# A step loop rebuilt over groups: the next step's first products between the last outputs, a current in two halves, and a count ahead of the residual

**Profile.** One profiled execution on the slowest core, in us unless ns is written; L12 is line 12 of the kernel. 1 busy time (PEld: TensorE's weight loads), 2 busy tenths in 40 slices (PEclk: granted clock), 3 DMA queues, 4 the chain that ended last, 5 costly groups with the idle time before them and its releaser, 6 DMA issues.

```text
span 177.0 us, 4548 instructions
## 1 busy us (share of the span) xinstructions
PE 151.4 (86%) x1500; PEld 92.9 (52%) x1501; DVE 110.6 (62%) x362; ACT 77.2 (44%) x157; POOL 60.8 (34%) x160
## 2 busy tenths in 40 slices
PE   7999997858995799998979887999987987999970
PEld 5878764324662555555433574655523664655320
DVE  0571658974867668778418286587654545996651
ACT  3563531236762414436516335244652444434740
POOL 2990000040005885900500074777000348971000
PEclk9999999999999999999965999999999999999998
DMA  4910000000000000001000000000010000000003
GB/s 146 334 55 0 0 4 1 2 0 4 2 0 4 4 0 0 4 0 32 0 0 11 22 0 0 4 2 4 2 28 0 0 0 0 0 0 0 0 0 124
DMA packets 3020, 3.48 MB, mean 20 GB/s; under 512 B 505, under 2 KB 2361, under 8 KB 3002
## 3 DMA queue, kind: packets, MB, share of 16 engines
q1 hardware_dynamic: 2858, 3.00, 5.3%
q10 hardware_dynamic: 144, 0.25, 0.4%
HBM read 2.73 MB, written 0.53 MB: 18 GB/s over the span
## 4 chain that ended last, share of the span: by engine, by line
PE 56%; DVE 20%; issue 8%; POOL 7%; ACT 4%; DVEq 2%; ACTq 0%; POOLq 0%
PE bank L599 8%; PE bank L581 7%; POOL shifted L471 7%; PE bank L666 6%; PE bank L611 5%; PE bank L617 5%; DVE sinv L1403 4%; PE bank L882 4%; PE bank L684 3%; DVE shifted L1396 3%; PE bank L564 3%; PE bank L889 2%; PE bank L651 2%; ACT big L995 2%; PE bank L763 1%
## 5 line engine op out<-in xcount | busy, mean ns | idle before, releaser
L471 POOL TENSOR_SCALAR shifted<-shifted,nmax 128x256 f32<-128x256 f32 x96 | 44.5, 486 | 46.3 <-DVE nmax L1396 46.3
L995 ACT ACTIVATE big<-bank 128x512 f32<-128x512 f32 x48 | 26.5, 595 | 39.0 <-PE bank L599 39.0
L599 PE MATMUL bank<-ident,shifted 128*128 128x128 f32 x192 | 27.1, 280 | 7.8 <-POOL shifted L471 6.0
L1396 DVE CUSTOM_DVE_ANT_0 shifted<-bank,zeros 128x256 f32<-128x256 f32 x64 | 22.7, 420 | 13.5 <-PE bank L581 13.5
L599 PEld LDWEIGHTS bank<-ident,shifted 128*128 128x128 f32 x192 | 20.5, 141 | 16.0 <-POOL shifted L471 11.1
L1403 DVE RECIPROCAL sinv<-bank 128x256 f32<-128x256 f32 x12 | 21.1, 1755 | 5.9 <-PE bank L617 5.8
L646 PE MATMUL bank<-constf,ident 128*128 128x512 bf16 x52 | 14.2, 382 | 0.7 <-DVE xc L1284 0.6
L1396 DVE CUSTOM_DVE_ANT_0 shifted<-bank,negm 128x256 f32<-128x256 f32 x32 | 11.3, 420 | 4.4 <-PE bank L581 4.3
L611 PE MATMUL bank<-big,v 128*32 128x256 f32 x192 | 12.9, 385 | 0.0
L1144 ACT ACTIVATE big<-bank,wfs 128x512 f32<-128x512 f32 x16 | 9.9, 686 | 6.6 <-PE bank L882 6.6
L617 PE MATMUL bank<-big,onesc 128*32 128x256 f32 x192 | 12.7, 381 | 0.0
(11 more groups left out here) (190 smaller groups left out, 215.2 us busy)
## 6 DMA issues: line engine op xcount, KB each, us to landing
xrev<-xrev_dram SPq DMA_DIRECT2D x1, 512.0 KB, 4.8
xin<-xtok_dram SPq DMA_DIRECT2D x1, 512.0 KB, 5.9
out_dram<-outT SPq DMA_DIRECT2D x2, 256.0 KB, 2.7
maskc<-maskc_dram SPq DMA_DIRECT2D x1, 256.0 KB, 5.7
kx<-kx_dram ACTq DMA_DIRECT2D x1, 248.0 KB, 3.1
wf<-wf_dram SPq DMA_DIRECT2D x3, 81.0 KB, 1.9
wx<-wx_dram SPq DMA_DIRECT2D x1, 216.0 KB, 3.0
constf<-constf_dram SPq DMA_DIRECT2D x1, 186.0 KB, 4.8
```

The lines of the kernel that those rows point to most:

```text
L471: last = nc.gpsimd.tensor_scalar(sh[b % NSH][:, ih, :], sh[b % NSH][:, ih, :], -1.0, nmax[:, b, ih:ih + 1], ALU.mult, ALU.add)
L599: mm = pe.transpose(bank[4 + b % 2][:, jh * S + ih * P:jh * S + (ih + 1) * P], sh[b % NSH][:, ih, jh * P:(jh + 1) * P], ident)
L995: nc.scalar.activation(flat(probT[b]), bank[4 + b % 2][:, :], ACT.Exp).then_inc(s_P, 1)
L1396: m = nc.vector.tensor_tensor_reduce(sh[b % NSH][:, ih, :], scores[:, ih * S:(ih + 1) * S], negm[:, ih, :] if masked else zeros[:, :], -1. ...
```

**Old kernel.**

- median of 3 runs: 178.69 us (177.94 to 178.85)
- the profiled execution: 178.85 us
- its span: 177.0 us
- PE busy: 151.4 us (86%)
- DVE busy: 110.6 us (62%)
- ACT busy: 77.2 us (44%)
- POOL busy: 60.8 us (34%)
- chain that ended last: PE 56%, DVE 20%, issue 8%, POOL 7%, ACT 4%

**Computes.**

```python
x = x + conv51x51_depthwise(group_norm(x))
t = tokens(x)
# attention with a mask; a key j is dropped if no sample "spikes" at j
q, k, v = ln(t) @ Wq + bq, ln(t) @ Wk + bk, ln(t) @ Wv + bv
cur = ln(t) @ Ws + bs
mem = decay * mem + cur[s]; spike = mem >= 1; mem = 0 where spike   # over 256 tokens
t = t + softmax(mask(q @ k.T / sqrt(32))) @ v @ Wo + bo
# step chain on h = ln(t)
for p in steps:                                   # 33
    op = argmax(h[0, 0, :19])
    y = softmax((h @ wq[op]) @ (h @ wk[op]).T / sqrt(32)) @ (h @ wv[op]) @ wo[op]
    h = where(attn_mask[op], y, h)
    h = where(ffn_mask[op], relu(h @ w1[op] + b1[op]) @ w2[op] + b2[op], h)
out = t + h
```

**Patch.** Ahead of the chain of steps: the product for the current is made in two parts, the one that needs only the first half of the tokens (rows 0 and 1) before the second half has been copied, and ACT copies its two parts at once; the product that counts the spikes is put ahead of the residual's transpositions. In the chain: the ring of tasks is replaced by semaphores for each kind of product and fixed banks. Queries and values of a group are issued between the turns of the samples. The sums of a group have banks of their own and, for the last group, come before the weighted values. Token 0 and the choice of the next step come after the tenth turn instead of the last. Where a kind 3 step is followed by one with attention, its weight products, its first queries and its first four samples' scores are issued between the outputs of groups 0, 1 and those of groups 2, 3. Where none follows, DVE adds the outputs to the result straight from the banks. The spare products of the loop are gone.

```diff
+            def current(qs):
+                for g in range(NG):
+                    for q in qs:
+                        a = max(q * LIF_CHUNK - LIF_WARM, 0)
+                        z = (q + 1) * LIF_CHUNK
+                        mm = pe.matmul(st.bank(K_CUR)[q * C:(q + 1) * C, LIF_LEN - z + a:LIF_LEN], wsb[:, g, :], xt[:, g, a:z],
+                                       start=(g == 0), stop=(g == NG - 1), tile_position=(0, q * C))
+                return mm
+
             for h in range(NH):
                 pe.wait_ge(s_ln, h + 1)
                 transposed_pe(pe, K_PRE + h, xh, h)
+                if h == 0:
+                    spare(SPAREB, 1)
             pe.wait_ge(s_bd, 1)
+            st.drained(pe, K_PRE + 1)
+            st.fill_wait(pe, K_CUR)
+            current((0, 1)).then_inc(s_cur, 1)
+            spare(SPAREB, 1)
             st.drained(pe, K_CUR)
-            st.fill_wait(pe, K_CUR)
-            for g in range(NG):
-                for q in range(GB):
-                    a = max(q * LIF_CHUNK - LIF_WARM, 0)
-                    z = (q + 1) * LIF_CHUNK
-                    mm = pe.matmul(st.bank(K_CUR)[q * C:(q + 1) * C, LIF_LEN - z + a:LIF_LEN], wsb[:, g, :], xt[:, g, a:z],
-                                   start=(g == 0), stop=(g == NG - 1), tile_position=(0, q * C))
-            mm.then_inc(s_task, 1)
+            current((2, 3)).then_inc(s_task, 1)
...
             def before_spikes():
 
-                spare(bank[5], 3)
+                spare(bank[5], 2)
                 pe.wait_ge(s_spk, 1)
                 st.fill_wait(pe, K_CNT)
                 pe.matmul(st.bank(K_CNT)[:, 0:S], onesb[:, :], spk[:, :], start=True, stop=True).then_inc(s_task, 1)
-                spare(bank[5], 9)
+                for h in range(NH):
+                    transposed_pe(pe, K_RES + h, tok, h)
+                spare(bank[5], 5)
                 pe.wait_ge(s_spk, 2)
...
+            def weighted(g):
+
+                for jh in range(NH):
+                    for q in range(GB):
+                        b = g * GB + q
+                        mm = pe.matmul(WEIGHED[g][q * C:(q + 1) * C, 0:S], v[:, jh, b, :], probT[b][:, jh, :],
+                                       start=(jh == 0), stop=(jh == NH - 1), tile_position=(0, q * C))
+                mm.then_inc(s_w, 1)
+
+            def summed(g):
+
+                out = SUMS[g]
+                for jh in range(NH):
+                    for q in range(GB):
+                        mm = pe.matmul(out[q * C:(q + 1) * C, S:2 * S], onesc[:, :], probT[g * GB + q][:, jh, :],
+                                       start=(jh == 0), stop=(jh == NH - 1), tile_position=(0, q * C))
+                mm.then_inc(s_y, 1)
...
+            def lead(a, gen):
+
+                weight_products(TASKB)
+                pe.wait_ge(s_even, gen)
+                pe.wait_ge(s_odd, gen)
+                diagonals_ready()
+                queries(0)
+                pe.wait_ge(s_qA, a + 1)
+                quad(0)
+                queries(1)
+
+            def attend(att, a, r, gen, ffn):
+
+                values_of(0)
+                pe.wait_ge(s_qA, a + 2)
+                pe.wait_ge(s_odd, gen - 1)
+                queries(2)
+                turn(att, 0)
+                pe.wait_ge(s_vA, a + 1)
+                values_of(1)
+                pe.wait_ge(s_odd, gen)
+                turn(att, 1)
+                wait(pe, s_nm, att, GB)
+                quad(1)
+                pe.wait_ge(s_qA, a + 3)
+                queries(3)
+                turn(att, 2)
+                pe.wait_ge(s_vA, a + 2)
+                values_of(2)
+                turn(att, 3)
+                pe.wait_ge(s_qA, a + 4)
+                values_of(3)
+
+                turn(att, 4)
+                turn(att, 5)
+                wait(pe, s_nm, att, 2 * GB)
+                quad(2)
+                turn(att, 6)
+                pe.wait_ge(s_P, att + GB)
+                pe.wait_ge(s_vA, a + 4)
+                weighted(0)
+                turn(att, 7)
+                summed(0)
+
+                turn(att, 8)
+                turn(att, 9)
+                wait(pe, s_nm, att, 3 * GB)
+                quad(3)
+                turn(att, 10)
+                pe.wait_ge(s_n, a + 1)
+                if ffn:
+                    pe.wait_ge(s_w1z, r)
+                    token0(TASKB)
+                pe.wait_ge(s_P, att + 2 * GB)
+                weighted(1)
+                if ffn:
+                    token0_row(TASKB)
+                turn(att, 11)
+                summed(1)
+
+                turn(att, 12)
+                turn(att, 13)
+                pe.wait_ge(s_P, att + 3 * GB)
+                if ffn:
+                    pe.wait_ge(s_rowc, r)
+                weighted(2)
+                summed(2)
+                turn(att, 14)
+                turn(att, 15)
+
+            def last_weighted(att, a):
+
+                pe.wait_ge(s_P, att + B)
+                pe.wait_ge(s_n, a + 2)
+                summed(3)
+                pe.wait_ge(s_n, a + 3)
+                weighted(3)
+
+            def close(att, a, r, gen, rA, rD, merged):
+
+                last_weighted(att, a)
+                relus_drained(rA, rD, 3, 1)
+                if merged:
+                    weight_products(DIAGB)
+                output(0, 0)
+                output(1, 1)
+                pe.wait_ge(s_n, a + NG)
+                strips((4, 5, 6, 7), (2, 3))
+                if merged:
+                    diagonals_ready()
+                    pe.wait_ge(s_even, gen + 1)
+                    queries(0)
+                    pe.wait_ge(s_qA, a + NG + 1)
+                    pe.wait_ge(s_even, gen + 2)
+                    quad(0)
+                relus_drained(rA, rD, 5, 3)
+                output(2, 4)
+                output(3, 5)
+                if merged:
+                    queries(1)
+
+            def next_lead():
                 pe.reg_alu(reg_next, reg_code, 2, ALU.bitwise_and)
                 with pe.If(pe.snap(reg_next) != 0):
-                    pe.reg_alu(reg_loads, reg_r, 16, ALU.mult)
...
-                    spare(bank[5], 1)
-                    k = K_HF + GB + 1
-                    t.drained(pe, k - 1)
-                    outputs(t, k, (0, 1))
-                    spare(bank[2], 1)
-                    t.drained(pe, k)
-                    hidden(r, 1)
-                    spare(bank[2], 3)
+                    att, a = pe.snap(reg_att), pe.snap(reg_att4)
+                    r, gen, rA, rD = pe.snap(reg_r), pe.snap(reg_gen), pe.snap(reg_rA), pe.snap(reg_rD)
+                    attend(att, a, r, gen, True)
+                    wait(pe, s_nm, att, B)
+                    pe.wait_ge(s_n, a + 2)
+                    strips((0, 1, 2, 3), (0, 1))
                     next_step(pe, b, reg_r, reg_op, reg_code)
-                    t.drained(pe, k + 2 + GB)
-                    outputs(t, k + 2 + GB, (2, 3))
-                    weight_products()
-                    spare(bank[0], 2)
-                    count_tasks(LATTF, True)
...
-            st.filled(act, K_CUR)
+            act.wait_ge(s_cur, 1)
             act.wait_ge(s_wsz, 2)
             nc.scalar.activation(curk[0:C, LIF_WARM:], st.bank(K_CUR)[0:C, LIF_WARM:LIF_LEN], ACT.Identity, bias=bsr[0:C, :])
             nc.scalar.activation(curk[C:2 * C, :], st.bank(K_CUR)[C:2 * C, 0:LIF_LEN], ACT.Identity, bias=bsr[C:2 * C, :])
+            st.filled(act, K_CUR)
             nc.scalar.activation(curk[2 * C:, :], st.bank(K_CUR)[2 * C:, 0:LIF_LEN], ACT.Identity, bias=bsr[2 * C:, :]).then_inc(s_da, 1)
...
+                    attend(att, a, r, True)
+                    hidden(hid, (0, 1, 2, 3), (0, 1), (0, 2, 3))
+                    next_step(act, b, reg_r, reg_op, reg_code)
+                    with act.If(act.snap(reg_code) < NONE):
+                        state(z, 1, 0, 0, s_even)
+                        state(z, 2, 1, 1, s_even)
+                    hidden(hid + GB, (4, 5, 6, 7), (2, 3), (0,))
+                    act.reg_alu(reg_next, reg_code, 2, ALU.bitwise_and)
+                    with act.If(act.snap(reg_next) != 0):
+                        queries(a + NG, 0)
+                    hidden(hid + GB, (4, 5, 6, 7), (2, 3), (2,))
                     act.reg_alu(reg_att, reg_att, B, ALU.add)
-                with act.If(kind == 3):
-                    b = act.snap(reg_step, min_val=0, max_val=NSTEPS - 1)
-                    t = Tasks(LATTF, act.snap(reg_task))
-                    k = K_HF + GB + 1
-                    token0(r)
-                    hidden(t, K_HF, 0, range(GB))
-                    outputs(t, k, (0, 1))
-                    hidden(t, k + 2, 1)
-                    outputs(t, k + 2 + GB, (2,))
+                    act.reg_alu(reg_att4, reg_att4, NG, ALU.add)
+                    act.reg_alu(reg_hid, reg_hid, 2 * GB, ALU.add)
+                    act.reg_alu(reg_z, reg_z, NG, ALU.add)
```

(131 more changed lines are left out.)

472 lines of the change are left out of this document (235 added, 237 removed).

**Predicted.** Bound, where the change acts, by PE's order and waits between engines at the seams. Gains 2.0 + 3.5 + 1.3 + 1.5 = 8.3 us, less about 1.0 given back: 178.7 - 7.3 = 171.4 us, range 168.0 to 175.5.

**Effect.** Change in run time: -5.2%.

The changed kernel takes 169.45 us (median of 10 runs, 168.83 to 170.66) against 178.77 us for the kernel before (10 runs): a ratio of 0.9475, 95% interval 0.9432 to 0.9517, or 9.4 us less. A few executions of some kernels were slower as a whole (over 1.5% above the same kernel's fastest); each ratio leaves them out, while each median in us keeps them.

What follows compares the result with a forecast made beforehand.

Steps and rivals of the forecast that it cites:

- the seam between the two steps with attention: From the last reciprocal to the next step's first turn: 14.0 us should become 9 to 10 us; net gain 3.5 us.
- The current: Ahead of the loop: only half the product (0.45) and one copy (0.34) follow the second half's copy, about 1.1 us less.
- The count: Ahead of the loop: DVE waited 1.30 us for the spike count, which stood behind the residual; 1.0 us of it gained.
- All of the current and the count on the path: Ahead of the loop: the gains of current and count, together 2.0 us, were all taken to shorten the kernel's time.
- The entry into the first attention: Before the first attention's first turn: it gains only the part from values no longer standing ahead, net 1.3 us.
- the values and the later queries return between later turns: Attention's later part: work moved from before the first turn costs time there, leaving the seam a net 3.5 us.
- the earlier reciprocal: Both attention steps: sums come first, so the last reciprocal starts about 0.9 us earlier; at the second, within the 3.5.
- The end: After the last attention: the earlier last reciprocal together with the direct addition gains 1.5 us.
- The direct addition: At the kernel's end: DVE adds outputs straight from the banks; counted with the earlier reciprocal in the 1.5 us.
- Given back: New branches and waits, and the state wait before the feed-forward step, cost about 1.0 us of the gain.
- The strongest way to the other side, the clock: Clock halves at seam and both attentions, and DVE's reciprocals hold up strips: about 181 us; slower was given 0.06.

**Why the prediction was right, and the term that was mis-sized.**

The prediction was 171.4 us (168.0 to 175.5), 7.3 us less than before; the kernel took 169.45, 9.4 us less by the ratio. Direction and mechanism were right; one term, the seam between the two steps with attention, was too small by 2.2 us, about all that the forecast missed. That the other terms came out so near is in part luck, as said at each. Counted by stages from the layer norm on, the two profiled executions differ by 9.2 us.

The main cause of the gain is the rebuilt loop: with the part ahead of it put back, the kernel was still 7.7 us faster than before (ratio 0.9569, 0.9503 to 0.9635, from three executions; 6.1 us by the median of all six). Inside it, most comes from the seam, which shrank from 17.31 us (first strips of one step to first turn of the next) to 11.46. Two things make most of it. The next step's weight products, queries and scores stand in PE's waits for relus: with this overlap undone alone, the seam took 14.35 us and the kernel 3.2 us more than the changed one (ratio 0.9656 for 0.9475). And the values and later queries no longer stand before the first turn: with this undone alone, the seam took 13.94 us and the kernel 3.8 us more (ratio 0.9687, with a wide interval, and both attentions in it). The rest is the last reciprocal, which starts 0.8 us sooner; no run undoes that alone. PE's own account of the seam agrees: its needed work there fell by 2.4 us (12.6 to 10.2 us), as that work moved into the attentions' later parts, and its time without needed work, idle or in spare products, by 3.4 us (4.7 to 1.3). The spare products themselves had held up nothing, since behind each PE still waited for another engine.

- **The current, 1.1 us predicted.** It assumed that half the product takes half the time. Half took 0.85 us (16 products), the whole had taken 0.87 (32), so the copies were done 0.7 us earlier and not 1.1. Each half leaves out two of four column strips, which had run beside the others; ACT's first copy also began 0.94 us after the start of the half, for 0.97 after the start of the whole. The Trainium skill says of column tiles (TensorEngine Tiling (Array Packing), Key Properties) that they "operate independently" and can run in parallel; by that page, the trace agrees, 0.85 against 0.87 us.
- **The count, 1.0 us predicted.** DVE's wait for it fell from 1.30 to 0.20 us. With the current, the mask row came 1.78 us earlier; predicted 2.0. The sum is near by luck: the current was sized too high, and the wait for the count went nearly whole where 1.0 us of it was taken.
- **All of the current and the count on the path: only partly so, as far as is known.** Alone on the kernel before, this part gave nothing (ratio 0.9989, 0.9938 to 1.0039): its profile shows the clock halved from about 55 to 59 us, where 16 score products took 2.09 us for 1.15. With four more spare products in it, it gave 1.0 us, with intervals that overlap. In the changed kernel, taking it out cost 1.7 us, with intervals that overlap a little.
- **The entry into the first attention, 1.3 us net predicted.** The first turn came 1.56 us sooner after the weight products, and the later part grew by 0.27: 1.3.
- **The seam, 3.5 us net predicted; 5.7 measured** (5.85, less 0.19 for the later part). The stretch from the last reciprocal to the first turn was forecast at 9 to 10 us and took 8.9. The step that failed is "the values and the later queries return between later turns": they came back at almost no cost. The later parts had been 88% full for PE (17.47 of 19.90 us) and had room for them (19.92 of 20.20 after): the one behind the seam grew by 0.2 us. The prediction set 0.5 to 1.5 us against the gain for this. It also counted the earlier reciprocal inside the 3.5 us; it came 0.8 us sooner after the first strips (2.56 us for 3.35) and added to the rest.
- **The end, 1.5 us predicted; 1.65 measured**, but made otherwise. The sums ahead of the values brought the last reciprocal 0.8 us nearer to the first strips (2.54 us for 3.35). The direct addition, the prediction's other reason, did not show in this execution: the last outputs ran at a halved clock (1.93 us for 1.07), and the last store was issued 2.5 us after they began, for 2.0 before; in an execution of the kernel with spares in its last step, where the clock was whole, it was 1.7 us. What was not foreseen is the store: the first half of the result is stored 4.2 us before the last store, not 1.3, and from the issue of the last store to the end of the span pass 2.6 us for 3.9. With the first store held back alone, the last stage took 0.7 us longer; the other 0.6 us stay unexplained. With the last outputs at the whole clock, the last stage took 12.1 to 12.4 us in five other kernels that add and store the same way.
- **Given back, 1.0 us predicted for new branches and waits; 1.2 measured**, which is no test of that reason. 0.3 us lie between the mask row and the feed-forward step, and 0.9 in that step, whose clock was halved from about 88.2 to 98.5 us (90.0 to 96.8 before). In an execution of the kernel with the same instructions up to its last step, the two together came to 0.5 us (38.94 and 7.13 us, for 37.70 and 7.90 before). That the term came out near 1.0 is luck, and what the branches cost is not shown.
- **The strongest way to the other side, the clock, did not come.** It stayed whole through both attentions and the seam, where PE was busy for 89% of the seam and 99% of the attentions' later parts; that the one made the other is not tested. Four spare products put back in the last step changed nothing (169.29 us, ratio 0.9472).

What stays open: why the halved stretches of the clock lie where they do. The kernel with spares in its last step alone has the same program up to there as the changed kernel, and in its execution the clock was halved from 56.0 to 59.4 us and from 90.1 to 93.5; in the changed kernel's it was whole from 50 to 88 us and halved from 88.2 to 98.5. So a difference of a microsecond in these stretches between two single profiles can't be put down to the code. The Trainium skill says of the clock gate (TensorE: Matmul & The Clock Gate, What's actually happening) that the number of matmuls before the first rise of the clock varies from run to run of one kernel. It says this of a kernel's start; here the traces show the like for the first fall in the middle, at 56.0 us in one execution and at 88.2 in the other.

**What to carry to other kernels.**

Fill a wait with work that now stands in front of the next critical instruction, and look first whether the place it is moved from or to has room on that engine: here about 2.4 us of work moved into each of two stretches with 2.4 us idle, and they grew by 0.3 and 0.2 us. A product made of column strips isn't halved by leaving out half the strips (0.85 us for 0.87 here). Judge a gain of a microsecond by several runs and against the granted clock of the same stretch, since a halved clock somewhere else can hide or double it.

**What the runs showed of the hardware that was not expected.**

- 16 products for two of four column strips took as long as 32 for all four: 0.85 and 0.87 us.
- A halved clock (1.2 GHz) appears at different places in executions of the same instructions: from 56.0 to 59.4 and 90.1 to 93.5 us in one, from 88.2 to 98.5 us in the other. In the second, PE had been busy for 3.6 of the 4 us from 84 to 88 us, just before it fell.
- Two stores of 256 KB issued 1.3 us apart landed 2.2 and 3.2 us after their issue in the kernel before; 4.2 us apart, 2.2 and 2.2 in the changed one. In five kernels with the same stores 3.3 to 3.6 us apart they landed after 2.2 and 2.6 to 2.9 us, and with 0.8 us between them after 2.6 and 2.8.
